# A recommendation tower: one-hots found in pairs on VectorE, and a later turn of the third tile

### Which function is being tuned?

```python
e = jnp.stack([tbl_0[ids[:, 0]], tbl_1[ids[:, 1]], ..., tbl_26[ids[:, 26]]], axis=1)
xactions = jnp.einsum('bfd,bgd->bfg', e, e)
z = xactions[:, TRIL_I, TRIL_J]            # 351 pairs, below the diagonal
h = jnp.concatenate([z, dense_ctx], axis=1)   # 367 numbers
h = jnp.maximum(h @ W_top1 + b_top1, 0.0)     # 512
h = jnp.maximum(h @ W_top2 + b_top2, 0.0)     # 256
y = h @ W_top3
```

### What was edited?

From the third table on, the row of ids is kept twice, the second copy less one (written by ScalarE). A comparison of both with one column of row numbers gives two neighbouring one-hots in one VectorE instruction of 128x1024. VectorE now compares seven chunks of every table, ScalarE one. The first comparisons are ordered anew: three of table 0 ahead of the first subtraction, one of table 1 ahead of its subtraction. On TensorE, and on ScalarE where the results are kept, the third tile's last turn, `turn(11)`, now comes behind `products(1, 3)`.

```diff
-TWO = (1, 4, 8, 10, 11)
-COMPARED = [n - 2 if f in TWO else n - 1 for f, n in enumerate(CHUNKS)]
+COMPARED = [n - 1 for n in CHUNKS]
...
-        ids_row = sb("ids_row", [P, ROWS, batch], I32)
+        ids_row = sb("ids_row", [P, ROWS, 2, batch], I32)
+        minus_one = sb("minus_one", [P, 1])
...
             products(1, 2)
             turn(10)
+            products(1, 3)
             turn(11)
-            products(1, 3)
             turn_z(0)
...
+            def make_two_onehots(f, c):
+
+                at = CHUNK_AT[f] + c
+                dve.wait_ge(row_less_one, f - 1)
+                if at + 1 >= ONEHOTS:
+                    dve.wait_ge(chunk_done, at - ONEHOTS + 2)
+                first = at % ONEHOTS
+                dve.tensor_scalar(onehot[:, first:first + 2, :].rearrange("v c s -> v (c s)"),
+                                  ids_row[:, f % ROWS, :, :].rearrange("v c s -> v (c s)"),
+                                  vocab[:, VOCAB_AT[f] + c:VOCAB_AT[f] + c + 1], None,
+                                  ALU.is_equal).then_inc(onehot_ready, 2)
...
-            make_onehot(0, 0, 2)
+            make_onehot(0, 0, 3)
             subtract_first(0)
-            make_onehot(0, 2, 4)
+            make_onehot(0, 3, 4)
             subtract_first(1)
             make_onehot(0, 4, COMPARED[0])
-            for f in range(1, N_LOOK):
+            make_onehot(1, 0, 1)
+            subtract(1)
+            make_onehot(1, 1, 4)
+            dve.wait_ge(onehot_ready, COMPARED_AT[1] + 4)
+            make_onehot(1, 4, COMPARED[1])
+            for f in range(2, N_LOOK):
 
                 subtract(f)
                 dve.wait_ge(low_ready, parts_ready(f))
-                make_onehot(f, 0, 2)
+                make_two_onehots(f, 0)
                 dve.wait_ge(onehot_ready, COMPARED_AT[f] + 2)
-                make_onehot(f, 2, 4)
+                make_two_onehots(f, 2)
                 dve.wait_ge(onehot_ready, COMPARED_AT[f] + 4)
-                make_onehot(f, 4, COMPARED[f])
+                make_two_onehots(f, 4)
+                make_onehot(f, 6, COMPARED[f])
...
+            def less_one(f):
+
+                act.wait_ge(row_in[f % ROWS], (f // ROWS + 1) * DMA)
+                act.activation(ids_row[:, f % ROWS, 1, :], ids_row[:, f % ROWS, 0, :], ACT.Identity,
+                               bias=minus_one[:, :]).then_inc(row_less_one, 1)
...
             keep_high(2)
+            less_one(2)
             last_onehot(1)
             keep_looked_up(0)
             keep_high(3)
+            less_one(3)
             last_onehot(2)
...
             keep_turned(10)
+            keep_products(1, 3)
             keep_turned(11)
-            keep_products(1, 3)
```

More of the change, by code:

```diff
@@ L130, in build @@
         onehot = sb("onehot", [P, ONEHOTS, batch], F32R)
-        distance = sb("distance", [P, 2, batch], F16)
+        distance = sb("distance", [P, 1, batch], F16)
         X = sb("X", [P, 2, N_GATHER, D])
@@ L161, in build @@
         ident_zero, ident_ready = sem("ident_zero"), sem("ident_ready")
-        numbered, vocab_ready = sem("numbered"), sem("vocab_ready")
+        numbered, vocab_ready, row_less_one = sem("numbered"), sem("vocab_ready"), sem("row_less_one")
         ids_in, row_in = sem("ids_in"), [sem(f"row_in{b}") for b in range(ROWS)]
@@ L198, in load_row @@
                     sp.wait_ge(onehot_act, FOUND_AT[f - ROWS + 1])
-                sp.dma_start(ids_row[:, f % ROWS, :], ids_look[f, :, :]).then_inc(row_in[f % ROWS], DMA)
+                sp.dma_start(ids_row[:, f % ROWS, 0, :], ids_look[f, :, :]).then_inc(row_in[f % ROWS], DMA)
             def load_table(f):
@@ L256, in _ @@
             pool.iota(vocab_col[:, 0:8], pattern=[[1, 8]], base=0, channel_multiplier=8).then_inc(numbered, 1)
+            pool.memset(minus_one[:, :], -1.0).then_inc(numbered, 1)
             pool.wait_ge(ident_zero, 1)
@@ L544, in make_onehot @@
                         dve.wait_ge(chunk_done, at - ONEHOTS + 1)
-                    dve.tensor_scalar(onehot[:, at % ONEHOTS, :], ids_row[:, f % ROWS, :],
+                    dve.tensor_scalar(onehot[:, at % ONEHOTS, :], ids_row[:, f % ROWS, 0, :],
                                       vocab[:, VOCAB_AT[f] + c:VOCAB_AT[f] + c + 1], None,
                                       ALU.is_equal).then_inc(onehot_ready, 1)
+            def make_two_onehots(f, c):
[8 more added lines that the diff above has]
+                                  ALU.is_equal).then_inc(onehot_ready, 2)
             def keep_turned(n):
@@ L672, in last_onehot @@
                 for c in range(COMPARED[f], CHUNKS[f]):
-                    act.activation(distance[:, c - COMPARED[f], :], ids_row[:, f % ROWS, :], ACT.Abs,
+                    act.activation(distance[:, c - COMPARED[f], :], ids_row[:, f % ROWS, 0, :], ACT.Abs,
                                    bias=vocab[:, VOCAB_AT[f] + c:VOCAB_AT[f] + c + 1], scale=-1.0).then_inc(distance_ready, 1)
@@ L732, in keep_h2 @@
                 act.activation(h2T[:, 0, 0:w], ps_parts[n][0][:, 0:w], ACT.Relu, bias=b2[:, 0:1]).then_inc(h2_act, 1)
-            act.dma_start(ids_row[:, 0, :], ids_look[0, :, :]).then_inc(row_in[0], DMA)
-            act.wait_ge(numbered, 1)
+            act.dma_start(ids_row[:, 0, 0, :], ids_look[0, :, :]).then_inc(row_in[0], DMA)
+            act.wait_ge(numbered, 2)
             act.copy(vocab[:, :], vocab_col[:, :]).then_inc(vocab_ready, 1)
@@ L747, in _ @@
             keep_high(4)
+            less_one(4)
             keep_turned(0)
@@ L751, in _ @@
             keep_high(5)
+            less_one(5)
             keep_turned(1)
@@ L755, in _ @@
             keep_high(6)
+            less_one(6)
             last_onehot(5)
@@ L758, in _ @@
             keep_high(7)
+            less_one(7)
             keep_turned(2)
@@ L762, in _ @@
             keep_high(8)
+            less_one(8)
             keep_turned(3)
@@ L766, in _ @@
             keep_high(9)
+            less_one(9)
             keep_turned(4)
@@ L770, in _ @@
             keep_high(10)
+            less_one(10)
             last_onehot(9)
@@ L773, in _ @@
             keep_high(11)
+            less_one(11)
             keep_turned(5)
```

### Where does the old version spend its time?

How to read it: one execution, slowest core, us unless ns; L and a number is a source line. 1 busy time by engine, 2 the same in 40 slices (tenths; PEclk the granted TensorE clock), 3 DMA queues, 4 the chain that set the end, 5 groups by cost and what they waited for, 6 DMA issues and landing times.

```text
span 106.5 us, 2438 instructions
## 1 busy us (share of the span) xinstructions
PE 98.9 (93%) x936; PEld 80.8 (76%) x936; DVE 72.2 (68%) x150; ACT 62.8 (59%) x122; POOL 63.6 (60%) x67
## 2 busy tenths in 40 slices
PE   4977999989999998999999999399999999998992
PEld 4854778757876775887778999289888896998991
DVE  5798999999999999999980449427451441563131
ACT  5273999998869699399743155463651133355210
POOL 3477777787887778878777777763777750000000
PEclk9999999999999999999999999966999999999999
DMA  2999969986858679777311111111111210000000
GB/s 65 268 335 384 385 209 272 318 199 242 246 176 321 175 292 309 257 208 160 103 49 49 49 55 55 52 49 31 49 49 49 63 60 6 0 9 0 0 0 1
DMA packets 8621, 14.92 MB, mean 140 GB/s; under 512 B 3557, under 2 KB 4069, under 8 KB 8610
## 3 DMA queue, kind: packets, MB, share of 16 engines
q1 hardware_dynamic: 6546, 10.57, 30.2%
q0 software_dynamic: 1920, 3.94, 12.7%
q10 hardware_dynamic: 144, 0.26, 0.7%
HBM read 14.76 MB, written 0.00 MB: 139 GB/s over the span
## 4 chain that ended last, share of the span: by engine, by line
PE 66%; DMA 10%; DVE 9%; POOL 6%; issue 5%; ACT 2%
PE ps_l L296 16%; PE ps_l L298 14%; PE ps_l L381 8%; POOL X L272 6%; PE ps_x L313 5%; PE ps_g L341 5%; PE ps_l L400 5%; DVE low L526 4%; DVE onehot L545 4%; PE ps_l L341 4%; DMA early<-in_tbl 4%; DMA X<-in_tbl,ids_all 3%; DMA ids_all<-in_ids 3%; PE ps_x L381 3%; PE ps_z L360 2%
## 5 line engine op out<-in xcount | busy, mean ns | idle before, releaser
L272 POOL DMA_INDIRECT X<-in_tbl,ids_all x60 | 62.8, 1046 | 22.7 <-issue 14.0
L296 PE MATMUL ps_l<-onehot,high 128*128 128x512 f32 x96 | 39.3, 409 | 2.4 <-DVE onehot L545 1.6
L298 PE MATMUL ps_l<-onehot,low 128*128 128x512 f32 x96 | 37.8, 394 | 0.0
L545 DVE TENSOR_SCALAR onehot<-ids_row,vocab 128x512 fp32r<-128x512 int32 x79 | 36.2, 504 | 1.3
L296 PEld LDWEIGHTS ps_l<-onehot,high 128*128 128x128 f32 x96 | 18.0, 187 | 12.6 <-DVE onehot L545 4.1
L298 PEld LDWEIGHTS ps_l<-onehot,low 128*128 128x128 f32 x96 | 18.1, 188 | 1.7
L526 DVE TENSOR_TENSOR low<-early,high 128x1024 fp32r<-128x1024 f32 x11 | 13.4, 1221 | 0.3 <-ACT high L656 0.3
L656 ACT CAST high<-early 128x1024 fp32r<-128x1024 f32 x11 | 11.5, 1050 | 2.5 <-DMA early<-in_tbl 2.5
L680 ACT ACTIVATE onehot<-distance 128x512 fp32r<-128x512 f16 x17 | 10.2, 628 | 4.3 <-PE ps_l L298 4.2
L673 ACT ACTIVATE distance<-ids_row,vocab 128x512 f16<-128x512 int32 x17 | 11.8, 727 | 0.0
L313 PE MATMUL ps_x<-ident,X 128*128 128x128 f32 x60 | 9.2, 276 | 1.6 <-DMA X<-in_tbl,ids_all 1.6
(11 more groups left out here) (57 smaller groups left out, 73.5 us busy)
## 6 DMA issues: line engine op xcount, KB each, us to landing
early<-in_tbl SPq DMA_DIRECT2D x11, 512.0 KB, 4.1
ids_row<-in_ids_look SPq DMA_DIRECT2D x11, 256.0 KB, 2.8
w<-in_W_top SPq DMA_DIRECT2D x4, 256.0 KB, 6.6
X<-in_tbl,ids_all POOLq DMA_INDIRECT x60, 2.8
early<-in_tbl SPq DMA_DIRECT2D x2, 256.0 KB, 3.4
ids_row<-in_ids_look ACTq DMA_DIRECT2D x1, 256.0 KB, 2.9
w<-in_W_top SPq DMA_DIRECT2D x1, 248.0 KB
ids_all<-in_ids SPq DMA_DIRECT2D x1, 54.0 KB, 3.1
```

Of the source, the lines that this page charges most:

```text
L272: pool.indirect_dma_start(out=X[:, t % 2, at, :], out_offset=None, in_=tables[f][:, :], in_offset=bass.IndirectOffsetOnAxis(ap=ids_all[:, ...
L296: pe.matmul(ps_l[f % 2][:, 0:batch], high[:, f % HIGHS, c, :], onehot[:, at % ONEHOTS, :], start=(c == 0), stop=False)
L298: pe.matmul(ps_l[f % 2][:, 0:batch], low[:, f % RING, c, :], onehot[:, at % ONEHOTS, :], start=False, stop=(c == CHUNKS[f] - 1)).then_inc( ...
L545: dve.tensor_scalar(onehot[:, at % ONEHOTS, :], ids_row[:, f % ROWS, :], vocab[:, VOCAB_AT[f] + c:VOCAB_AT[f] + c + 1], None, ALU.is_equal ...
```

### How fast was the old version?

| | |
|---|---|
| median of 3 runs | 109.75 us (107.03 to 110.41) |
| profiled execution, its own time | 108.36 us |
| span of that execution | 106.5 us |
| TensorE matmul, busy | 98.9 us (93%) |
| VectorE, busy | 72.2 us (68%) |
| ScalarE, busy | 62.8 us (59%) |
| GpSimd, busy | 63.6 us (60%) |
| VectorE in 30 to 40 us | 9.79 of 10 us |
| ScalarE in 30 to 40 us | 8.03 of 10 us |
| granted TensorE clock, mean | 0.984 |

### Faster or slower?

Slower: a run takes 7.8% more time than it did.

| | before | after |
|---|---|---|
| median | 107.4 us (107.03 to 110.41, 10 runs) | 116.4 us (114.97 to 117.76, 10 runs) |
| ratio to before | 1 | 1.0782, 95% interval 1.0722 to 1.0842 |
| span of the profiled execution | 106.5 us | 114.6 us |
| VectorE busy | 72.2 us | 69.0 us |
| ScalarE busy | 62.8 us | 64.2 us |

What follows compares the result with a forecast made beforehand. VectorE and TensorE together were taken to bound the look-ups, then the wait for the third tile's last gathered rows. From 109.75 us, 2.2 (look-ups, earlier start) and 1.0 (that wait) gave 106.55; predicted 106.5, between 104.0 and 109.0.

Steps and rivals of the forecast that it cites:

- The start of the sum: Time of the kernel before, taken as 109.75 us, from which the expected gains of 3.2 us were subtracted.
- A pair costs about 0.75 us: VectorE in the look-up stage: two comparisons in one instruction estimated at 0.75 us, giving 4.0 us a table.
- TensorE then sets the pace, and with an earlier start 2.2 us are won: Look-up stage: TensorE paces; of 2.6 us lost and up to 0.5 from an earlier start, 2.2 us come back.
- The gathers follow the comparisons and move with them: GpSimd in the look-up stage: gathers shift along with VectorE's comparisons; no separate size was given.
- Products fill the 1.6 us wait for gathered rows: 1.0 us: TensorE, third tile's last turn: 1.10 us of products fill the 1.6 idle; 1.0 counted, the copy being less covered.
- ScalarE is even: ScalarE gains ten passes and loses five comparisons of two passes, each near 0.73 us: no net change.
- The other side: VectorE: a pair costs 0.93, ten tables add 2.8 us, moved turn returns 1.0, total 111.5 us; slower got 0.08.
- mean of 4.2 us a table: VectorE before the change, from the third table on: about 4.5 us with seven comparisons, 4.0 with six, average 4.2.

### Why was the prediction wrong?

The main cause of the 7.8%: with comparisons of 128x1024 GpSimd's gathers in the look-up stage were held up longer, two of them went beside one table instead of three, and as GpSimd had no slack in that stage, its last gather began 7.4 us later. With each pair issued as two instructions and everything else of the change kept, the kernel took 108.9 us instead of 116.4.

- **The start of the sum, 109.75 us, was too high.** It was the median of three runs; ten gave 107.4, and 3.2 less than that would have been 104.2.
- **"A pair costs about 0.75 us": right.** It measured 0.758; a single one takes 0.482. VectorE's time for a table fell to 4.07 us; forecast were 4.0.
- **"TensorE then sets the pace, and with an earlier start 2.2 us are won": true only where the gathers don't bind, and the figure by luck.** With 32 of the 60 gathers left in both kernels, the eighth turn came 2.2 us earlier with the change. But the second table's products began 1.0 later there, where up to 0.5 earlier was forecast, and the look-ups from there on gained 3.2, where some 2 were. The start did come forward, from 10.73 to 10.28, in the kernel with the pairs split, whose first products ran at 0.23 us. With all 60 gathers, TensorE waited 9.5 us ahead of its turns for gathered rows, against 1.6 before, and most of the look-ups' gain never showed.
- **"The gathers follow the comparisons and move with them": the step that failed.** The sum had no term for a longer gather, as if its length were fixed and only its start hung on the comparisons. GpSimd was in fact the third engine without slack in the look-ups: between gathers it idled only 0.3 us, and a table of 4.4 us held just three of them. Their lengths were not fixed either. Undisturbed, one takes 0.94 to 0.95 us; the mean before was 1.046, after the change 1.203. That the mean lay above 0.95, and that single gathers took 1.53 beside VectorE's work, stood in the trace of before.
- **How VectorE holds a gather.** Among pairs one took 1.39 us and ended 0.12 behind the end of the third pair. In the kernel before, a gather among single comparisons likewise ended 0.12 behind the end of one (34.87 and 34.75), but that end was never far off: it took 1.01. The pairs' delay of 0.45 pushed the next gather to the start of a subtraction, which held it too: 2.07 us. Most of that is the subtraction's: with the pairs split, a gather that began as early in one took 1.93, and the pair behind the subtraction added the other 0.14. Together with the two gaps of 0.3 that fills 4.06 us, a whole table. With pairs compared in another form, as two arrays with one in PSUM, an instruction took 1.22 us and gathers beside it only 0.94: the length alone does nothing. The Trainium skill's page "SBUF — State Buffer", section "Who interferes with whom", has this as a lock: a `tensor_scalar`, an operation with one value, can run in a mode that takes the ports VectorE shares with GpSimd for the whole instruction, and an operation on two arrays contends only where both lie in SBUF. The traces agree in three points: the pair's rate (512 more elements cost 0.276 us, where 1,024 elements of a subtraction take 1.22), the gather's end 0.12 behind the pair's end, and no delay once one input lay in PSUM.
- **"Products fill the 1.6 us wait for gathered rows: 1.0 us": too much.** With the two changes of order alone the last rows landed 0.7 us later, TensorE still waited 1.2 for them and 0.2 for ScalarE's copy, and the next products began at 70.26 instead of 70.81. At the same granted clock of 1.00 that kernel took 107.4 us against 107.7. Where gathers come early, the order costs: with half of the gathers TensorE stood 0.9 us for ScalarE's copies behind the moved turn, and of the 2.2 us 1.4 were left there. The prediction had named that copy as less covered.
- **"ScalarE is even": right.** Its busy time went from 62.8 to 64.2 us, and nothing waited long for its new passes.
- **The other side was named with the wrong cause.** It supposed that a pair saves nothing; the pair saved what was forecast, and the time was lost on an engine that the sum did not hold. Its mean of 4.2 us a table was low, too: of the ten tables six had seven comparisons and four had six, 4.3 by its own figures, which makes 110.9 and not 111.5.

Not tried: gathers issued so that none begins at a subtraction's start. So it is open whether the pairs could then keep what they gain; that they start the delay is shown by the run without them, in which the one gather of 1.93 was followed by the old rhythm.

### What carries over to other kernels?

When an engine's instructions are made longer or faster, look at the engines that work beside it and are not in the diff. A mean duration well above the shortest of the same instruction is a sign that something holds it, and an engine whose gaps are all as short as a bare issue (0.3 us here) has no slack. Where GpSimd issues gathers on the path, many short comparisons with one value on VectorE can beat few long ones, even though they keep VectorE busier.

### What did the runs show of the hardware?

- A subtraction of two arrays in SBUF also holds a gather that begins under it. With the pairs compared as two arrays, one in PSUM, the five gathers that began in a subtraction of 128x1024, 0.6 us or more ahead of its end, took 1.41 to 1.92 us and ended 0.81 to 0.82 behind its end; those that began 0.04 ahead of one took 0.94 to 0.95. The Trainium skill's page "SBUF — State Buffer", section "Who interferes with whom", says that an instruction with two SBUF inputs contends with GpSimd's reads, and these gathers read their ids from SBUF.
- Small delays lock into a rhythm: with the change, a hold of 0.45 us on one gather, beside VectorE's period of 4.07, cost a whole gather per table, since it moved the next start into the longest hold.
